# A graph network of seven edge layers on one core: the last two chunks of a layer, of 8 and 4 tiles, become one of 12

**Profile.** One profiled execution on the slowest core, in us unless ns is written; L12 is line 12 of the kernel. 1 busy time (PEld: TensorE's weight loads), 2 busy tenths in 40 slices (PEclk: granted clock), 3 DMA queues, 4 the chain that ended last, 5 costly groups with the idle time before them and its releaser, 6 DMA issues. The chain is left out here.

```text
span 5809.1 us, 77012 instructions
## 1 busy us (share of the span) xinstructions
PE 3364.0 (58%) x19314; PEld 2715.4 (47%) x19314; DVE 3420.7 (59%) x11138; ACT 1873.5 (32%) x4993; POOL 3558.5 (61%) x3547
## 2 busy tenths in 40 slices
PE   5877447776277773566626665466633677624443
PEld 5777335554255552444525554355532555523333
DVE  8766457777566665445554545354474787753334
ACT  1222157785133442343414443244421222110000
POOL 0777567772477762777627774677704777227773
PEclk9887667887667776555655555555556655655555
DMA  5333254442244441222312222322212333211112
GB/s 226 112 105 105 63 124 122 125 120 45 69 121 121 122 101 28 75 80 80 55 48 80 75 81 40 84 75 81 74 17 85 126 127 119 55 28 53 53 53 39
DMA packets 297195, 492.40 MB, mean 85 GB/s; under 512 B 117381, under 2 KB 202706, under 8 KB 291523
## 3 DMA queue, kind: packets, MB, share of 16 engines
q0 software_dynamic: 125952, 291.63, 19.8%
q1 hardware_dynamic: 170819, 195.85, 10.7%
HBM read 398.47 MB, written 88.83 MB: 84 GB/s over the span
## 5 line engine op out<-in xcount | busy, mean ns | idle before, releaser
L1006 PE MATMUL bank<-ring,O 128*128 128x264 f32 (+2 forms) x4400 | 1346.0, 463 | 468.2 <-DVE acc L910 444.2
L910 DVE TENSOR_TENSOR acc<-acc,bank 128x264 f32 (+2 forms) x2200 | 758.6, 345 | 1137.9 <-PE bank L1006 895.6
L1006 PEld LDWEIGHTS bank<-ring,O 128*128 128x128 f32 x4400 | 985.4, 282 | 740.4 <-DVE acc L910 585.6
L1052 ACT ACTIVATE Otmp<-iota_f,meta 128x128 bf16<-128x128 f32 x2200 | 694.3, 386 | 0.0
L1169 POOL DMA_INDIRECT ring<-table_l,meta x440 | 423.5, 962 | 357.0 <-POOLq L1404 193.9
L1348 POOL DMA_INDIRECT ring<-table_l,meta x440 | 415.5, 944 | 315.8 <-ACTq L1341 182.0
L854 POOL DMA_INDIRECT ring<-table_l0a,meta x440 | 469.4, 1067 | 222.0 <-issue 123.9
L854 POOL DMA_INDIRECT ring<-table_l1a,meta x440 | 435.9, 991 | 255.7 <-POOLq L1411 121.9
L854 POOL DMA_INDIRECT ring<-table_l0b,meta x440 | 463.7, 1054 | 209.8 <-issue 120.0
L854 POOL DMA_INDIRECT ring<-table_l1b,meta x440 | 434.0, 986 | 224.0 <-issue 120.7
L259 POOL DMA_INDIRECT sorted_edges<-rec,dest x416 | 406.0, 976 | 261.9 <-DVE dest L334 135.4
(11 more groups left out here) (295 smaller groups left out, 7020.6 us busy)
## 6 DMA issues: line engine op xcount, KB each, us to landing
ODT<-dst_onehots SPq DMA_DIRECT2D x105, 640.0 KB, 3.9
sorted_edges<-padt SPq DMA_DIRECT2D x20, 1452.0 KB, 30.4
ring<-sorted_edges SPq DMA_DIRECT2D x21, 1320.0 KB, 6.1
evr<-in_edge_attr SPq DMA_DIRECT2D x51, 512.0 KB
ring<-table_l,meta POOLq DMA_INDIRECT x880
dst_onehots<-ODT SPq DMA_DIRECT2D x21, 640.0 KB, 3.7
ring<-table_l0a,meta POOLq DMA_INDIRECT x440
ring<-table_l0b,meta POOLq DMA_INDIRECT x440
```

Of the source, the lines that this page charges most:

```text
L910: v.tensor_tensor(a, a, psS[t % 3][:, 0:WS], ALU.add).then_inc(ac_done.h, 1)
L1006: pe.matmul(psS[t % 3][:, 0:WS], O[gq % 3][:, i % 4, :], ring[:, slot(c, i), 0:WS], start=True, stop=True).then_inc(sg_done.h, 1)
L1052: ins = a.activation(tmp[:, i, :], iota_f[:, :], ACT.Abs, scale=-1.0, bias=e_ld[:, t + i:t + i + 1])
```

**Old kernel.**

| what | before |
|---|---|
| median of three runs | 5826.71 us (5821.5 to 5828.23) |
| profiled execution: time / span | 5810.84 us / 5809.1 us |
| instructions | 77012 |
| TensorE matmul busy | 3364.0 us (58%) |
| VectorE busy | 3420.7 us (59%) |
| ScalarE busy | 1873.5 us (32%) |
| GpSimd busy | 3558.5 us (61%) |
| granted clock, mean | 0.652 |
| DMA | 492.40 MB, mean 85 GB/s |

**Task.**

```python
def gat_conv(x, src, dst, W, a_src, a_dst, b, concat):
    H, C = a_src.shape
    h = (x @ W).reshape(N, H, C)
    al_s = (h * a_src).sum(-1)
    al_d = (h * a_dst).sum(-1)
    e = jax.nn.leaky_relu(al_s[src] + al_d[dst], SLOPE)
    m = jax.ops.segment_max(e, dst, num_segments=N)
    m = jnp.where(jnp.isfinite(m), m, 0.0)
    ex = jnp.exp(e - m[dst])
    denom = jax.ops.segment_sum(ex, dst, num_segments=N)
    alpha = ex / (denom[dst] + 1e-16)
    msg = alpha[:, :, None] * h[src]
    out = jax.ops.segment_sum(msg, dst, num_segments=N)
    out = out.reshape(N, H * C) if concat else out.mean(axis=1)
    return out + b
...
# block 2: t = gelu([h[src], edge_vector] @ Wt + bt), attention q . k, softmax over dst
# block 3: agg = segment_sum(relu(x[src] @ W1.T + b1), tgt)
```

**Change tried.** The list of chunk sizes ends in one chunk of 12 tiles. There are 23 chunks and not 24; the tiles, their order and every loop over chunks stay as they are.

```diff
-SIZES = [8] + [20] * 21 + [8, 4]
+SIZES = [8] + [20] * 21 + [12]
 NCH = len(SIZES)
 KM = max(SIZES)
 T0 = [sum(SIZES[:c]) for c in range(NCH + 1)]
```

**After the run.** Run time went down by 1.1%.

The changed kernel takes 5763.53 us (median, 5759.81 to 5767.25) against 5826.09 us: 62.6 us less, a ratio of 0.9894 with a 95% interval of 0.9877 to 0.9911.

A forecast was written before the change was run, and what follows sets the result against it. Gathers pace a layer's steady part, the last 4-tile chunk's chain its softmax end. Saved: 9 + 5 + 9 + 3 × 7.6 + 6 − 2.4 = 49 us, giving 5777 us, range 5764 to 5793.

The forecast's parts named there:

- The second layer, 9 us: Second layer's end: eight adds and one chain take 16.1 us, adds and product need about 7, so about 9 go.
- The first layer, 14 us: First layer's end: loses 9 us, plus an estimated 5 for one chunk's masks, which begin after a 2.32 us wait.
- the attention layer, 6 us: End of the sixth layer, edge attention: removing the last chunk's chain should give 6 us.
- the opening of the prediction: Steady part of a layer: GpSimd's gathers set the pace, one tile per 1.25 us.
- The third to fifth layer, 7.6 us each: Third layer's end: 12.2 us, adds need 4.6, so 7.6 go; the same taken for fourth and fifth.
- the 11 us of slack between last gather and use: Second layer: last gather starts at 2155.97, the 8-tile chunk's logits take input only at 2167.64, without a transfer wait.
- the way to slower that the prediction named: Four added gathers bind in every layer, removed chain proves hidden: 7 × 3 us, about 5848 us; slower given 0.02.
- The last layer, 2 to 3 us worse: Last layer, no softmax: twelve gathers instead of eight land 5 us later, twelve tiles follow instead of four.

**Why the prediction was right, and which terms were off.**

The forecast was 5777 us, 49 us less, in a range of 5764 to 5793; measured were 5763.5 us, 62.6 us less. The direction and the mechanism held; the time lies half a microsecond below the range's low end, which the terms below explain in part.

**The main cause.** Before a chunk of a softmax layer can be summed, a chain of small steps is handed between VectorE, TensorE and ScalarE, beside the sums of the chunk before it. At a layer's end the chain of the last chunk, of 4 tiles, had only eight tiles' sums to hide behind, and merging that chunk into the one before removes it in six layers. In the second layer the last eight adds, from the end of the add before them, took 6.0 us instead of 16.1; in all six layers together they took 30.1 us instead of 79.4. These 49.3 us are most of the 54 by which the layers are shorter. With a layer's last 12 tiles in three chunks the kernel took 5882 us, in two 5825, in one 5763. With the last chunk kept but its steps from the scans to the exponentials left out, the last eight adds took 44.8 us in all six layers, and the kernel 28.8 us less than before (95% interval 18.6 to 37.8). So the steps are seven tenths of what goes at the layers' ends, and between three and six tenths of the whole gain by the kernel's time. The other 14.7 us at the ends go only with the chunk itself: its rescale and the refill of the sums, which no run takes apart.

**The second layer, 9 us.** Right: 9.0 us. Two small errors nearly cancel in it: the last eight adds and their product took 6.0 us and not the 7 of the sum, so the end gave 10.1, and about 1 us was lost elsewhere in the layer.

**The first layer, 14 us, and the attention layer, 6 us.** Both mis-sized: 18.8 us (with 5.7 us between two traces of the same kernel before) and 12.4 us. In the first layer the last eight adds fell by 10.0 us, where the sum had 9, and the four adds ahead of them, with the 4-tile chunk's masks that were built just before, from 11.5 to 5.4 us, where it had 5. The other 2.7 us lie further ahead and are within the spread. In the attention layer the last eight adds fell by 6.7 us, where the sum had 6; it missed the dot products that are computed one chunk after another ahead. Those of the 4-tile chunk stood alone at the end of the 20-tile chunk, after a wait of 1.83 us. With them gone that chunk's part, from its first one-hots to those of the next chunk, fell from 20.9 to 17.9 us. That three groups of dot products rather than two stand in the chunk before cost nothing: 21.6 us against 23.1. Where in these layers a chunk of 20 tiles in the middle was cut into 12 and 8, the first layer grew by 27.1 us and the attention layer by 18.6, while the third to fifth stayed within 1.6: in the layers that work ahead, a small chunk has to hold the work ahead for a large one. There the opening of the prediction, that the gathers set the pace at 1.25 us a tile, doesn't hold either: a 20-tile chunk took 28.7 us in the first layer and 27.1 in the attention layer, against 25.6 in the third.

**The third to fifth layer, 7.6 us each.** Over-sized: 5.0, 7.4 and 4.8 us. The ends gave what the sum had, 7.8, 7.5 and 7.2 us in the last eight adds. What it left out is that the 11 us of slack between last gather and use, read in the second layer, don't hold for these. Here the 20-tile chunk ahead passes in 19.2 to 19.6 us, so twelve gathers bind: the logits' input waits 1.71, 1.60 and 1.28 us for a transfer and comes after 21.4 to 21.5 us. This was the way to slower that the prediction named, in a small form; it takes about 2 us in each of three layers and does not reach the second, and the first four adds of the merged chunk give about as much back. From the start of the last gather to the end of the layer the gain is 7.6, 6.9 and 6.2 us. The rest of what is missing in the third and fifth layer, 2.6 and 1.5 us, lies ahead of the last gather, where two traces of the kernel before differ by 2.1 and 1.4, so it can't be laid to the change.

**The last layer, 2 to 3 us worse.** Right: 568.0 us against 565.0. With 8 and 4 restored there alone, its end was 2.4 us shorter, and the kernel's time the same within its spread.

**What stays open.** The layers' lengths account for 54 us, the medians say 62.6, and the forecast sum was 49, so only 5 of the 13 us by which it fell short are accounted for above. The profiled executions of the kernel before lay at 5811 and 5816 us, its timed ones at medians of 5820 to 5826 in three sessions; the changed kernel's profiled execution (5760) lies beside its timed ones (5761 to 5767). These 8 us are not found in any stage; quick executions under the profiler would explain them, which is not shown.

**What to carry to other kernels.**

In a pipeline over chunks like this one, the cost of the last chunk is mostly its dependent chain, however few tiles it holds; a small last chunk saves work only if the wait for its data is what ends the layer. Ask for each layer which it is: the six with a chain gained 5 to 19 us from one chunk less, the one that only waits for gathered rows lost 3. And where stages work two chunks ahead, a small chunk still has to hold the work ahead for a large one, and here the two came one after the other, so a small chunk before a large one is the expensive kind: 27 us in one layer for cutting 20 tiles into 12 and 8.

**What the runs showed of the hardware.**

The gathers of 128 rows by GpSimd issue every 1.25 us (0.94 each and 0.30 between), but the rows land well after the last is issued: in the last layer of the changed kernel the last gather starts at 5683.27, and TensorE, whose wait ends with a transfer, starts its sums at 5692.04.

```profile
5683.27 0.94 POOL L1348 DMA_INDIRECT ring<-table_l,meta  x1 [0.30 <-issue]
...
5692.04 2.43 PE L1389 MATMUL bank<-ring,O 128*128 128x128 f32 x9 [9.12 <-DMA ring<-table_l,meta]
```

That is 8.8 us, and 8.3 us in the kernel before (5736.99 to 5745.24), some seven times the issue interval. The Trainium skill, "DMA: Bandwidth & Descriptors", section "Anatomy of one DMA — SWDGE (gpsimd) path", gives a fit of about 2.0 us plus bytes over 436 GB/s for one software-issued DMA, an estimated 2.2 us for such a gather of 64 KB. The measured delay is four times that, so the fit does not give it for this one, the last of a row of gathers; no run here shows how much of it is queueing.
